# Four small loads, each issued as a transfer of 120 partitions and one of 8, in a conditioned mixing kernel

### What does this kernel compute?

```
h   = gelu(cond @ W0 + b0);  h = gelu(h @ W1 + b1)
att = softmax(h @ W2 + b2)                        # 128 x 8
agg_w = einsum('bk,koi->boi', att, weight[..., 0])
agg_b = att @ bias_k
out = x + einsum('boi,bih->boh', agg_w, x) + agg_b[:, :, None]
```

### Which lines change?

Conditioning, W0, W1 and the weight table are each loaded by two transfers, the first of 120 partitions and the second of the last 8, on the same queue as before. The same bytes go to the same places. The waits on their semaphores are raised by 16 for each added transfer.

```diff
+        def load_apart(queue, dst, src, landed):
+            for rows in (slice(0, P - Q // 4), slice(P - Q // 4, P)):
+                queue.dma_start(dst[rows], src[rows]).then_inc(landed, 16)
...
                     sp.dma_start(slot(0)[:, 0, :], x_eights[0, :, 0, :]).then_inc(first_quad_in, 16)
-                    sp.dma_start(w1_sb[:], w1).then_inc(w1_in, 16)
+                    load_apart(sp, w1_sb, w1, w1_in)
                     sp.dma_start(w2_sb[:], w2).then_inc(w2_in, 16)
                     sp.dma_start(slot(0)[:, 1, :], x_eights[0, :, 1, :]).then_inc(x_in[0], 16)
...
-            act.dma_start(cond_sb[:], cond).then_inc(cond_in, 16)
-            act.dma_start(w0_sb[:], w0).then_inc(w0_in, 16)
+            load_apart(act, cond_sb, cond, cond_in)
+            load_apart(act, w0_sb, w0, w0_in)
             act.dma_start(b0_sb[:], b0.rearrange("(a p) -> a p", a=1)).then_inc(w0_in, 16)
             act.dma_start(b1_sb[:], b1.rearrange("(a p) -> a p", a=1)).then_inc(w1_in, 16)
             act.dma_start(b2_sb[:], b2.rearrange("(a k) -> a k", a=1)).then_inc(w2_in, 16)
-            act.dma_start(wsets[:], weight.rearrange("k (g o) i a -> g k (o i a)", g=TR * TG)).then_inc(wsets_in, 16)
+            for groups in (slice(0, TR * TG - 1), slice(TR * TG - 1, TR * TG)):
+                act.dma_start(wsets[groups.start * K:groups.stop * K, :],
+                              weight.rearrange("k (g o) i a -> g k (o i a)", g=TR * TG)[groups]).then_inc(wsets_in, 16)
             act.dma_start(bias_sets[:], bias_k).then_inc(bias_sets_in, 16)
...
-            pe.wait_ge(cond_in, 16)
+            pe.wait_ge(cond_in, 32)
...
-            pe.wait_ge(w0_in, 32)
+            pe.wait_ge(w0_in, 48)
...
-            pe.wait_ge(w1_in, 32)
+            pe.wait_ge(w1_in, 48)
...
-            pe.wait_ge(wsets_in, 16)
+            pe.wait_ge(wsets_in, 32)
```

### Where does the old version spend its time?

One profiled execution on the slowest core, in us unless ns is written; L12 is line 12 of the kernel. 1 busy time (PEld: TensorE's weight loads), 2 busy tenths in 40 slices (PEclk: granted clock), 3 DMA queues, 4 the chain that ended last, 5 costly groups with the idle time before them and its releaser, 6 DMA issues.

```text
span 163.4 us, 1633 instructions
## 1 busy us (share of the span) xinstructions
PE 122.7 (75%) x562; PEld 60.9 (37%) x562; DVE 95.7 (59%) x88; ACT 74.5 (46%) x70; POOL 99.1 (61%) x104
## 2 busy tenths in 40 slices
PE   0469304999999999999999999999999999200000
PEld 0246202444444454444545444444545454000000
DVE  2016992077776677776777766777767777600000
ACT  0350000066765666655676655767556666500000
POOL 1016208088888788888888887888888883000000
PEclk9999955699999999999999999999999999955555
DMA  5999999999999999999999999999999999999995
GB/s 167 398 392 423 423 425 421 417 423 421 425 431 427 425 429 427 425 423 427 431 425 429 427 423 429 431 423 429 431 421 429 433 421 429 431 423 429 431 425 213
DMA packets 9465, 67.47 MB, mean 413 GB/s; under 512 B 756, under 2 KB 1270, under 8 KB 1270
## 3 DMA queue, kind: packets, MB, share of 16 engines
q1 hardware_dynamic: 4656, 33.63, 49.8%
q10 hardware_dynamic: 4806, 33.82, 49.1%
HBM read 33.89 MB, written 33.55 MB: 413 GB/s over the span
## 4 chain that ended last, share of the span: by engine, by line
PE 73%; DVE 7%; DMA 3%; POOL 2%; ACT 1%; issue 1%; DVEq 0%; POOLq 0%
PE psum L345 69%; DMA cond_sb<-in_cond_dram 3%; DVE blocks L270 2%; DVE blocks L273 2%; DVE ring L286 2%; POOL staged_blocks L175 2%; PE psum L329 1%; ACT L209 1%; PE psum L315 1%; PE psum L303 0%; PE psum L299 0%; PE psum L297 0%; PE psum L301 0%; DVE blocks L279 0%; PE psum L310 0%
## 5 line engine op out<-in xcount | busy, mean ns | idle before, releaser
L345 PE MATMUL psum<-staged_x,staged_blocks 64*128 64x512 f32 x512 | 113.0, 601 | 9.1 <-POOL staged_blocks L175 9.1
L286 DVE TENSOR_SCALAR ring<-psum,bias_mixed 64x1024 f32<-64x1024 f32 x64 | 82.1, 1283 | 34.9 <-PE psum L345 34.4
L219 ACT ACTIVATE ring<-psum,bias_mixed 64x1024 f32<-64x1024 f32 x64 | 71.0, 1110 | 59.6 <-PE psum L345 59.2
L345 PEld LDWEIGHTS psum<-staged_x,staged_blocks 64*128 64x128 f32 x512 | 54.2, 190 | 67.7 <-issue 67.7
L169 POOL COPY staged_x<-ring 128x2048 f32<-128x2048 f32 x32 | 60.4, 1889 | 2.1 <-DVE att_blocks L254 2.1
L175 POOL TENSOR_SCALAR staged_blocks<-blocks,sample_mask 128x128 f32<-128x128 f32 x64 | 39.1, 623 | 24.6 <-PE psum L345 17.8
L158 POOL COPY bias_wide<-bias_sets 8x128 f32<-8x128 f32 x2 | 0.5, 281 | 9.6 <-DMA bias_sets<-in_L_cond_bias_k_dram 9.6
L293 PE MATMUL psum<-identity,cond_sb 128*128 128x128 f32 x1 | 0.5, 477 | 6.3 <-DMA cond_sb<-in_cond_dram 6.3
L329 PE MATMUL psum<-wsets,att_blocks 32*128 32x256 f32 x32 | 4.1, 631 | 0.0
L270 DVE STREAM_TRANSPOSE blocks<-psum 128x1024 f32<-128x1024 f32 x2 | 3.7, 1910 | 0.2 <-PE psum L329 0.2
L273 DVE STREAM_TRANSPOSE blocks<-psum 128x1024 f32<-128x1024 f32 x2 | 3.6, 1865 | 0.0
(11 more groups left out here) (31 smaller groups left out, 12.6 us busy)
## 6 DMA issues: line engine op xcount, KB each, us to landing
out_dram<-ring ACTq DMA_DIRECT2D x16, 2048.0 KB, 26.4
ring<-in_x_dram SPq DMA_DIRECT2D x15, 2048.0 KB, 23.2
ring<-in_x_dram SPq DMA_DIRECT2D x2, 1024.0 KB, 6.3
wsets<-in_L_cond_weight_dram ACTq DMA_DIRECT2D x1, 128.0 KB, 8.5
cond_sb<-in_cond_dram ACTq DMA_DIRECT2D x1, 64.0 KB, 5.5
w_sb<-in_L_cond_W_dram SPq DMA_DIRECT2D x1, 64.0 KB
w_sb<-in_L_cond_W_dram ACTq DMA_DIRECT2D x1, 64.0 KB
b_sb<-in_L_cond_b_dram ACTq DMA_DIRECT2D x2, 0.5 KB
```

The lines of the kernel that those rows point to most:

```text
L219: last = nc.scalar.activation(place(g, i, 1 - i), out_row(g, i, 1 - i), ACT.Identity, bias=bias_mixed[half(1 - i), 1, g:g + 1])
L286: last = nc.vector.tensor_scalar(place(g, i, i), out_row(g, i, i), bias_mixed[half(i), 0, g:g + 1], None, ALU.add)
L345: last = nc.tensor.matmul(psum[:, k * H + b * BANK:k * H + (b + 1) * BANK], staged_blocks[half(i), p, ri, :, :, :].rearrange("p e u q -> p ...
```

### How long did it take before?

| | before |
|---|---|
| median of 3 runs | 164.57 us (164.48 to 164.73) |
| the profiled execution's own time | 164.92 us |
| its span in the profile | 163.4 us |
| busy: PE, DVE, ACT, POOL | 75%, 59%, 46%, 61% |
| DMA queues 1 and 10, share of 16 DMA engines' span | 49.8% and 49.1% |
| moved | 67.47 MB in 9465 packets, mean 413 GB/s |

### What did the forecast say?

The prediction took the DMA engines as the bound: later issues and starts add 0 us, small packets on eight engines up to 0.25 us, taken as 0.2, so 164.57 + 0.2 = 164.8 us, between 164.2 and 165.3.

### Did it help?

About level: a run takes 0.38% more time than it did.

| | before | after |
|---|---|---|
| median | 164.63 us (164.48 to 164.97, 7 runs) | 165.34 us (165.09 to 165.47, 7 runs) |
| ratio, side by side | | 1.0038, 95% interval 1.0027 to 1.0050 |
| profiled execution, its span | 164.92 us, 163.4 us | 165.42 us, 164.0 us |

The kernel is slower by 0.38%, about 0.6 us. In a second comparison on another chip the same two kernels stood at 1.0024 (1.0013 to 1.0035), about 0.4 us. So the change costs 0.4 to 0.6 us. The likeliest outcome of the prediction was no change; a slower kernel had a chance of 0.28. By its ratio the first comparison is 165.2 us on the 164.57 us that were forecast from; the median that was measured, 165.34 us, lies just above the range's end of 165.3.

What follows compares the result with a forecast made beforehand.

Steps and rivals of the forecast that it cites:

- no change: Whole kernel: the time stays within 0.2% of before, chance 0.53.
- a slower kernel: Whole kernel: the time rises by more than 0.2%, chance 0.28.
- the added issues: At the start, one more issue of about 0.45 us on SyncE's queue and three on ScalarE's; 0 us at the end.
- The bound: Whole kernel: all 16 DMA engines busy (share 1.01), 426 GB/s until 161 us, not the chain of waits through TensorE.
- a later start of the attention: At the start: hidden as long as queued loads keep the DMA engines fed, 0 us at the end.
- the attention's delay: At the start: the attention begins 0.3 to 0.6 us later, and none of it reaches the end.
- The bias table: At the start: it lands about 1.5 us later, and none of this reaches the end.
- The uneven share: In the cut loads: 15 engines take 8 rows each, 8 engines one more each, one engine is spared its 32 rows.
- the price of a packet: On the loaded DMA engines: 0.03 us per small packet, from the first 10 us; eight more make 0.25 us.
- The way to the other side: At the end: the spared engine ends last, its 36 packets worth up to 1 us, time 164.0 us; faster had 0.19.
- the likelier case: At the end: one of the loaded eight engines is the last, so all 0.25 us reach the end.
- The 161.7 us: At the end: where the next straggler stops, about 161.7 us, if the engine that ends last is spared.

### Why the prediction had the right mechanism, but too small a cost for small packets

**The main cause.** Each of the four tables was cut into a transfer that runs on 15 DMA engines and one that runs on 8. Eight engines so get a row and a completion more for each table, and one of the eight is the engine that ends the kernel. The DMA engines are busy nearly without a pause (share 1.01 from 10 us on) until 161 us, so what an engine gets more comes out at its end. In the trace after, the eight engines stand 0.43 us behind seven others early in the run, and in the last store the seven end at 161.19 to 161.38 us, the eight at 161.75 to 163.49 us. The last completion was at 162.96 us before, and the time rose by 0.6 us (0.4 us when measured again). Two runs separate the packets from the added issues. With the four tables loaded whole and a second load of their last 8 rows behind each, which puts the same packets on eight engines, the time rose by 0.3 us (ratio 1.0018, 1.0009 to 1.0027). With second loads of one row each, which go to an engine with about 1.6 us to spare, the same four added issues cost nothing (ratio 1.0001, 0.9989 to 1.0013). That shows half to three quarters of the cost; no run of its own shows the rest.

**The bound was read rightly.** The prediction took the DMA engines for the bound and gave a later start of the attention (the small network on TensorE, VectorE and ScalarE) no weight. The first product begins 0.8 us later after the change. With the attention made late by 4.4 us and no transfer added, the time rose by only 0.2 us (ratio 1.0013). The forecast of 0.3 to 0.6 us for the attention's delay held for its first transpose (0.4 us later), but the first product behind it waits for W0's two transfers and the bias behind them, which made 0.8 us of it. The bias table, forecast 1.5 us later, was read 2.2 us later (13.22 us against 11.04), still ahead of the product that needs it at 13.92 us.

**The added issues cost nothing that can be measured in the time**, as forecast: four added one-row loads at the same places left it at a ratio of 1.0001. Nor did seven of the engines of the change come later early in the run (33.73 us, against 33.75 us for the mean of all 16 before). But with the one-row loads, the same early completions average 34.03 us, though only one engine has added packets. Two kernels with no load added have 33.75 us (before) and 33.63 us (the late attention). So in this one trace small loads at the start seem to shift engines that carry none of them, and the shift did not reach the end.

**The uneven share was there as forecast.** The prediction expected 15 engines with 8 rows and 8 engines with one, one engine spared. The page has 7 packets more for each cut load, which is 15 and 8 completions in place of 16; and the completions of an early load of x stand as one early, seven unmoved, eight late.

**The step that failed is the price of a packet.** The prediction put 0.03 us on each of eight added packets, 0.25 us on a loaded engine, and took 0.2 us into its sum, which left "no change" as the likeliest case. That price came from the mean over the first 10 us, where many small packets are already there, and was meant for added ones. The measured size is 0.43 us for four rows and four completions (0.39 us in the repeat), about 0.05 us a packet. No single price fits, however: the spared engine has 36 packets fewer in the same four tables and stands only 0.53 us ahead of the seven (0.67 us in the repeat), about 0.02 us a packet, where the prediction gave up to 1 us. The packets themselves are short: 27 ns for a row of 512 bytes and 9 ns for a completion, 0.03 us for the pair back to back. What isn't in them comes behind: with sixteen loads of one row added in the middle of the loads of x, the next 8 KB packet of their engine took 1.508 us in place of 0.31, and in all 2.2 us were lost where the small packets last 0.47 us. With sixteen added loads of 8 rows there, the time rose by 2.3 us, near 0.15 us for a row and its completion.

**The way to the other side didn't come about.** The prediction gave 164.0 us if the engine that is spared were the one that ends last. It isn't: with sixteen added loads of 8 rows, the eight engines that get none of them, the spared one included, have all finished by 161.88 us, while the kernel before ends at 162.96. So the engine that ends last is among the loaded eight. The forecast took this for the likelier case but had no row that told which; that it came out so was not derived. Which of the eight it is stays open, but it isn't the one that takes loads of a single row: with sixteen of those added, that engine lost 2.2 us and the time rose by 0.6 us only. The 161.7 us to which the end was to fall back was misread as well: the last engine but one ends at 162.16 us, so at most 0.8 us could have been won.

**What stays open.** The parts don't add up evenly. Cutting the three tables of ScalarE's queue costs 0.35 us, cutting W1 alone costs nothing (ratio 0.9990, 0.9980 to 1.0001), and the copies of 8 rows give 0.3 us where the change has 0.4 to 0.6. The 0.4 us of the repeat and the 0.3 us have intervals that overlap (1.0013 to 1.0035 and 1.0009 to 1.0027), but W1's cut puts a row and a completion on each of the eight engines too and costs nothing. So how much a small packet costs seems to hang on what the engine has around it, and no run takes that apart. Nor is it known how the cost divides between rows and completions, nor why more is lost behind small packets than in them. A cut of the four tables into 112 and 16 rows was to show the first and took 0.6 us more than before, but its packet count (48 more and not 64) shows that the weight table was cut unevenly there too, so it doesn't answer the question.

### What carries over to other kernels?

When the DMA engines bound a kernel, ask which engine ends last and what it carries, and don't only add bytes: a cut of a load into row counts that don't divide by 16 moves work between engines, and the packet counts in the profile tell how many engines a transfer used. Price an added small packet by what the engine loses with it (here 0.05 to 0.07 us where it cost something, and nothing measurable for W1's), not by its own duration. A later issue or a later start of the other engines costs little as long as loads are queued: here 0.2 us for a start 4.4 us later. A cost that rides on the last engine alone is only visible in the last microsecond of the windows, where the share falls to one engine in sixteen.

### What did the runs show of the hardware?

- A run of small packets costs a DMA engine more behind it than in it: 16 rows of 512 bytes with their completions passed in 0.47 us, and the 8 KB packet behind took 1.508 us in place of 0.31. With the eight-row loads, eight such packets took 1.47 to 1.77 us. Why isn't shown. The first 8 KB packets of the kernel before, at the start of the span, took 0.9 to 1.3 us as well.
- The 16 engines don't end together. Before, 15 have written their last completion by 162.16 us and the last one does so at 162.96. Most of this isn't lost at the start. Behind the middle of its transfer, the last completion is 0.4 us late in the loads up to 39 us, and 0.85, 1.01, 1.13, 1.29, 1.44, 1.57 and 1.63 us late in the stores that land from 102 to 143 us; from there on it stays at 1.63 us. The kernel after shows the same growth (1.59, 1.74, 1.88 and 1.93 us in the last four of these stores). The cause is open.
- When only loads run, an eighth takes 4.97 us (33.75 to 38.72 us); when only stores run, 4.90 us. Both are 16 packets of 8 KB on each engine.
